# Int8 writes in place of a magic constant and clips, in the feed-forward quantisation of a ViT layer on Trainium2

## The chip, the cores and the metric

One Trainium2 chip, all 8 of its cores. Each core runs the same program on one image of a batch of 8, and the cores exchange nothing. The metric is the device time of the slowest core in microseconds (us), the median of the runs; less is better.

## What is computed

For each image: pixels are gathered along a Hilbert curve at three patch sizes and projected to 256 tokens of 192 features; then one attention block with 12 heads and its residual; then a feed-forward block with its residual. The change touches only the end of the feed-forward block, whose reference is

```python
q = jnp.clip(jnp.round(x / scale), qmin, qmax) * scale      # _fq
h = jnp.einsum('bsd,hd->bsh', x, _quant_weight(W1)) + b1    # 192 -> 768
h = jax.nn.gelu(h, approximate=False)
h = _fq(h, s_gelu, -128.0, 127.0)
y = jnp.einsum('bsh,dh->bsd', h, _quant_weight(W2)) + b2    # 768 -> 192
y = _fq(y, s_out, -128.0, 127.0)
h = h + y                                                   # the residual of the layer
```

So both the 768 features and the 192 outputs of a token are divided by a scale, rounded to a whole number and limited to -128 to 127.

## The kernel before, in words

The program of each engine is written out by hand. An engine runs its own instructions in order; semaphores are the only link between engines. The features lie transposed, as 6 tiles f = 0 to 5 of 128 features (partitions) by 256 tokens; the outputs as 2 tiles t = 0, 1 of 128 tokens by 192 features.

At the end of the layer TensorE multiplies the 6 tiles one after the other (`up`, L593 to L597, three float32 matmuls for a tile), and ScalarE takes each from PSUM through the Gelu (L751, into `gel`, float32). Then comes the quantisation of a tile in up to three steps, with float32 numbers throughout:

- step 0 multiplies by 1/scale and adds MAGIC = 1.5 * 2^23, which leaves a rounded number (into `rnd`, float32). GpSimd does it for tiles 1, 3 and 4 (`POOL_F`, L327), VectorE for 0 and 2 (L947), and for tile 5 ScalarE does the multiplication alone (L755);
- step 1, on VectorE, subtracts MAGIC and clips from below (L957); for tile 5 it adds and subtracts MAGIC (L951). It writes `qg`, bfloat16;
- step 2, on VectorE, clips from both sides, `qg` onto itself (L960).

The order of these 14 VectorE instructions is the list `QUANT_ORDER`; the semaphore `quant_step` counts them, and each step waits for the one before it on its tile. TensorE has started both output tiles with the bias (L604) and adds the six tiles' products in the order of the list's steps 2, waiting for each (L609, two bfloat16 matmuls for a tile, one for each output tile).

The two output tiles are scaled out of PSUM into `yb`, float32: tile 0 by VectorE (L963), tile 1 by ScalarE (L759). VectorE then rounds both with MAGIC (L967), clips both (L970), and multiplies by the scale and adds the residual `hid` (L973). SyncE waits for L973 of each tile and stores it (L262). The kernel ends when both stores have landed.

Of the kernel before, what the change touches and what calls it, by code (L numbers as in the profile page):

```python
# [18 lines left out]
U32 = mybir.dt.uint32  # L19
U16 = mybir.dt.uint16  # L20
U8 = mybir.dt.uint8
I32 = mybir.dt.int32
ALU = mybir.AluOpType
ACT = mybir.ActivationFunctionType
# [3 lines left out]
P = 128  # L28
# [3 lines left out]
D = 3 * E  # L32
# [47 lines left out]
def vit_layer(nc, a, out):  # L80
    with ExitStack() as ctx:
# [54 lines left out]
        u1A, u1D, u2 = ffn[:, F_A:F_A + HID], ffn[:, F_D:F_D + HID], ffn[:, F_2:F_ALL]  # L136
        w1A, w1D = sb("w1A", [P, HID], F32R), sb("w1D", [P, HID], F32R)
        w2q = sb("w2q", [P, FT, D], BF16)
        gel, rnd = sb("gel", [P, FT, N]), sb("rnd", [P, FT, N])
        qg = sb("qg", [P, FT, N], BF16)  # L140
        yb = sb("yb", [P, TT, D])
        busy = sb("busy", [P, 512], BF16)

        ps = ctx.enter_context(nc.psum_tensor("ps", [P, 8, 512], F32))
# [93 lines left out]
        hidb_ready, last_head_begun = sem("hid_with_bias"), sem("last_head_first_keys")  # L238
        absmax, scales_ready = sem("absmax"), sem("scales_ready")
        w_rounded, quantised = sem("ffn_rounded"), sem("ffn_quantised")  # L240
        quant_step, pool_rounded = sem("features_quantised_step"), sem("features_rounded_by_pool")
        last_scaled = sem("last_features_scaled")
        products_scale, bias_ready = sem("products_scale"), sem("output_bias_ready")
        y_scaled = [sem(f"output{t}_scaled") for t in range(TT)]
        y_step, y_ready, stored = sem("y_step"), sem("y_ready"), sem("stored")

        block = ctx.enter_context(nc.Block())

# [16 lines left out]
        @block.gpsimd  # L265
        def _(pool):
            gp = nc.gpsimd

            gp.memset(o2w[:], 0.0).then_inc(zeros, 1)
            gp.memset(spread[:].bitcast(F32), 0.0).then_inc(zeros, 1)  # L270

            gp.memset(V[:, :, :, DH:2 * DH], 1.0).then_inc(v_ones, 1)
            gp.memset(shift[:].bitcast(F32), 0.0).then_inc(zeros, 1)
            pool.wait_ge(zeros, 3)

            gp.memset(KK[0:E, :, 1, :].bitcast(F32), 0.0).then_inc(zeros, 1)
            pool.wait_ge(zeros, 4)
            pool.wait_ge(v_ones, 1)
            gp.memset(KK[E:P, :, 0, :].bitcast(F32), 0.0).then_inc(zeros, 1)
            gp.memset(wlD[E:P, :].bitcast(F32), 0.0).then_inc(zeros, 1)  # L280
            pool.wait_ge(zeros, 6)

            gp.memset(spread[HALF:HALF + 1, 1, 0, :, :, 3, 0:1].bitcast(F32), 1.0).then_inc(key_ones, 1)
            pool.wait_ge(loaded["cst"], 16)
            pool.wait_ge(key_ones, 1)
            pool.wait_ge(low0_cut, 1)
            for b in (5, 6, 9, 10):
                first, end = BATCH[b]
                gp.tensor_scalar(pick_row[:, first * P:end * P], low0[:, (first - FIRST0) * P:(end - FIRST0) * P],  # L289
                                 cst[:, C_ID_ROW:C_ID_ROW + 1], None, ALU.is_equal).then_inc(compared_by_pool, 1)  # L290
            pool.wait_ge(loaded["tok"], 16)
            gp.tensor_copy(id_r[:], ident).then_inc(id_r_ready, 1)
            cols = ident[:, 0:HALF].rearrange("p (ih d) -> p ih d", d=DH)
            for k, part, blocks in ((0, 0, Q_HIGH), (0, 1, Q_LOW), (1, 0, K_HIGH), (1, 1, K_LOW)):
                for b in blocks:
                    gp.tensor_copy(spread[0:HALF, k, part, :, :, b, :].rearrange("p i h d -> p (i h) d"),
                                   cols[0:HALF]).then_inc(spread_ready, 1)

            pool.wait_ge(loaded["qkv"], 16)
            rawA, rawD = qkv[:, Q_A:Q_A + 3 * D], qkv[:, Q_D:Q_D + 3 * D]  # L300
            pool.wait_ge(w_hi, 2)
            gp.tensor_tensor(wlA[:], rawA, whA[:].bitcast(F32), ALU.subtract).then_inc(w_split, 1)
            gp.tensor_tensor(wlD[0:E, :], rawD[0:E, :], whD[0:E, :].bitcast(F32), ALU.subtract).then_inc(w_split, 1)


            pool.wait_ge(scales_ready, 1)
            for u, k in ((u1A, INV1), (u1D, INV1), (u2, INV2)):
                gp.tensor_scalar(u, u, scal[:, k:k + 1], MAGIC, ALU.mult, ALU.add).then_inc(w_rounded, 1)  # L308
            for n, (u, w) in enumerate(((u1A, w1A[:]), (u1D, w1D[:]), (u2, w2q[:].rearrange("p f d -> p (f d)")))):
                pool.wait_ge(w_rounded, n + 1)  # L310
                gp.tensor_scalar(w, u, -MAGIC, 1.0, ALU.add, ALU.mult).then_inc(quantised, 1)
                if n == 0:

                    for t in range(TT):
                        read(pool, "v", t)
                        gp.tensor_tensor(V[:, t, :, 0:DH], V[:, t, :, 0:DH], qkv[:, Q_BV:Q_BV + D].rearrange(
                            "p (h d) -> p h d", h=HEADS), ALU.add).then_inc(values_ready, 1)

            for t in range(TT):
                read(pool, "h", t)  # L320
            pool.wait_ge(loaded["owt"], 16)
            gp.tensor_tensor(hidb[:], hid[:], owt[:, O_BO:O_BO + D].unsqueeze(1).to_broadcast([P, TT, D]),
                             ALU.add).then_inc(hidb_ready, 1)

            for f in POOL_F:
                read(pool, "up", f)
                gp.tensor_scalar(rnd[:, f, :], gel[:, f, :], scal[:, I_GELU:I_GELU + 1], MAGIC, ALU.mult,  # L327
                                 ALU.add).then_inc(pool_rounded, 1)

        @block.tensor  # L330
        def _(pe):
# [270 lines left out]

            for t in range(TT):
                mm(downs[t], ones[0:1, :], bs[:], start=True, stop=False)  # L604
            order = [f for f, step in QUANT_ORDER if step == 2]
            for n, f in enumerate(order):
                pe.wait_ge(quant_step, QUANT_ORDER.index((f, 2)) + 1)
                for t in range(TT):
                    last = mm(downs[t], qg[:, f, t * P:(t + 1) * P], w2q[:, f, :], start=False, stop=(n == FT - 1))  # L609
                    if n == FT - 1:  # L610
# [3 lines left out]
        def _(act):  # L614
# [134 lines left out]
            for f in range(FT):  # L749
# [1 line left out]
                free(nc.scalar.activation(gel[:, f, :], i[:, 0:N], ACT.Gelu, bias=owt[:, O_B1 + f:O_B1 + f + 1]),  # L751
                     "up", f)

            read(act, "up", FT - 1)
            nc.scalar.activation(rnd[:, FT - 1, :], gel[:, FT - 1, :], ACT.Copy,  # L755
                                 scale=scal[:, I_GELU:I_GELU + 1]).then_inc(last_scaled, 1)

            act.wait_ge(products_scale, 1)
            nc.scalar.activation(yb[:, 1, :], take(act, "down", 1)[:, 0:D], ACT.Copy,  # L759
                                 scale=scal[:, CS:CS + 1]).then_inc(y_scaled[1], 1)  # L760

        @block.vector
        def _(dve):
# [174 lines left out]
            lo_parts("y", YA, YB, YD, y_hi)  # L938


            made = {}
            for n, (f, stage) in enumerate(QUANT_ORDER):
                made[f, stage] = n + 1
                g, r = gel[:, f, :], rnd[:, f, :]
                if stage == 0:
                    read(dve, "up", f)
                    v.tensor_scalar(r, g, scal[:, I_GELU:I_GELU + 1], MAGIC, ALU.mult, ALU.add).then_inc(quant_step, 1)  # L947
                elif stage == 1 and f == FT - 1:

                    dve.wait_ge(last_scaled, 1)  # L950
                    v.tensor_scalar(qg[:, f, :], r, MAGIC, MAGIC, ALU.add, ALU.subtract).then_inc(quant_step, 1)  # L951
                elif stage == 1:
                    if f in POOL_F:
                        dve.wait_ge(pool_rounded, POOL_F.index(f) + 1)
                    else:
                        dve.wait_ge(quant_step, made[f, 0])
                    v.tensor_scalar(qg[:, f, :], r, MAGIC, NEG_CLIP, ALU.subtract, ALU.max).then_inc(quant_step, 1)  # L957
                else:
                    dve.wait_ge(quant_step, made[f, 1])
                    v.tensor_scalar(qg[:, f, :], qg[:, f, :], POS_CLIP, NEG_CLIP, ALU.min, ALU.max).then_inc(  # L960
                        quant_step, 1)

            v.tensor_scalar(yb[:, 0, :], take(dve, "down", 0)[:, 0:D], scal[:, CS:CS + 1], None, ALU.mult).then_inc(  # L963
                y_scaled[0], 1)
            for t in range(TT):
                dve.wait_ge(y_scaled[t], 1)
                v.tensor_scalar(yb[:, t, :], yb[:, t, :], MAGIC, MAGIC, ALU.add, ALU.subtract).then_inc(y_step, 1)  # L967
            for t in range(TT):
                dve.wait_ge(y_step, t + 1)
                v.tensor_scalar(yb[:, t, :], yb[:, t, :], NEG_CLIP, POS_CLIP, ALU.max, ALU.min).then_inc(y_step, 1)  # L970
            for t in range(TT):
                dve.wait_ge(y_step, TT + t + 1)
                v.scalar_tensor_tensor(yb[:, t, :], yb[:, t, :], scal[:, S_OUT:S_OUT + 1], hid[:, t, :], ALU.mult,  # L973
                                       ALU.add).then_inc(y_ready, 1)


POOL_F = (1, 3, 4)


QUANT_ORDER = ((0, 0), (0, 1), (2, 0), (0, 2), (1, 1), (2, 1), (1, 2), (2, 2), (3, 1), (3, 2), (4, 1), (5, 1), (4, 2),  # L980
               (5, 2))

CLOCK_START, CLOCK_NORM, CLOCK_NORM2 = 12, 10, 6

# [97 lines left out]
```

## Time and profile before

| | us |
|---|---|
| median of 3 runs (lowest, highest) | 68.89 (68.62, 68.90) |
| the profiled execution, its own time | 68.63 |
| its span on the slowest core (core 5) | 66.8 |
| spans of the 8 cores | 65.3 to 66.8 |
| busy in the span: TensorE, VectorE, ScalarE, GpSimd | 53.6, 43.0, 35.6, 27.1 |
| instructions: TensorE, VectorE, ScalarE, GpSimd | 423, 129, 91, 37 |

The span goes from the first to the last instruction of the slowest core; the 1.83 us between it and the execution's own time lie around it. All times of the trace below count from the start of the span. The names are PE for TensorE, PEld for its weight loads, DVE for VectorE, ACT for ScalarE, POOL for GpSimd, SP for SyncE.

### The profile page before, as it was taken

What the parts mean: (1) busy time and instruction counts of PE and PEld (TensorE: products, weight loads), DVE (VectorE), ACT (ScalarE), POOL (GpSimd) and SP (SyncE); (2) the same over time, 40 slices, a digit from 0 to 9 for tenths busy, and PEclk for the clock granted to TensorE, in tenths of its full rate; (3) what the DMA queues carried; (4) which work ended last, traced back from release to release, by engine and by line L of the source; (5) the groups of instructions that cost most, each with busy time, mean ns of one, the idle gap of its engine ahead of it and who ended that gap; (6) DMA issues with size and microseconds to landing.
All of it is one profiled execution on the core that took longest, in us unless ns stands there. A gap on an engine that the chain in (4) does not pass through costs nothing.

```text
span 66.8 us, 1237 instructions; the slowest of 8 cores (65.3 to 66.8 us)
## 1 busy us (share of the span) xinstructions
PE 53.6 (80%) x423; PEld 36.9 (55%) x423; DVE 43.0 (64%) x129; ACT 35.6 (53%) x91; POOL 27.1 (41%) x37
## 2 busy tenths in 40 slices
PE   1999874996949968599878999999699995999300
PEld 0331763976616345598858876865456723695100
DVE  3349989594533999935766665766327295589760
ACT  5122294334651880427773999766244879395200
POOL 6999499997293000000599079300000000055000
PEclk9999999999999999757999999999999999999995
DMA  0899999995000000000000000000000000000002
GB/s 0 236 286 279 365 321 364 348 245 189 0 0 0 0 5 5 0 10 0 0 0 0 0 0 0 0 0 10 0 0 0 0 0 0 0 0 0 0 20 98
DMA packets 1157, 4.64 MB, mean 69 GB/s; under 512 B 128, under 2 KB 384, under 8 KB 1024
## 3 DMA queue, kind: packets, MB, share of 16 engines
q1 hardware_dynamic: 1152, 4.58, 21.8%
q8 instruction: 3, 0.05, 0.3%
q14 instruction: 2, 0.02, 0.1%
HBM read 4.38 MB, written 0.20 MB: 69 GB/s over the span
## 4 chain that ended last, share of the span: by engine, by line
PE 47%; DVE 22%; ACT 9%; issue 6%; POOL 5%; DMA 5%; DVEq 1%; POOLq 0%; ACTq 0%
PE ps L489 6%; POOL pick_row L289 5%; PE ps L507 5%; DMA early<-in_cst 5%; PE ps L450 5%; PE ps L479 4%; PE ps L349 4%; DVE rawmax L822 3%; DVE pick_row L782 2%; PE ps L564 2%; ACT KK L615 2%; ACT gel L751 2%; PE ps L460 2%; DVE stats L828 2%; PE ps L381 2%
## 5 line engine op out<-in xcount | busy, mean ns | idle before, releaser
L337 PE MATMUL ps<-busy 128*128 128x512 bf16 x30 | 9.7, 480 | 1.4 <-DVE busy L772 1.4
L794 DVE COPY_PREDICATED ps<-upper,ps 128x96 f32<-128x96 int32 (+4 forms) x24 | 7.7, 323 | 3.1 <-PE ps L349 2.4
L327 POOL TENSOR_SCALAR rnd<-gel,scal 128x256 f32<-128x256 f32 x3 | 1.7, 586 | 17.0 <-ACT gel L751 16.8
L730 ACT ACTIVATE prob<-ps 128x512 f32<-128x512 f32 x11 | 6.0, 596 | 3.7 <-PE ps L489 3.7
L905 DVE TENSOR_REDUCE shift<-ps 128x2 fp32r<-128x512 f32 x12 | 7.7, 684 | 0.3 <-PE ps L479 0.3
L308 POOL TENSOR_SCALAR ffn<-ffn,scal 128x768 f32<-128x768 f32 (+1 forms) x3 | 3.0, 1020 | 11.8 <-DVE scal L895 11.8
L349 PE MATMUL ps<-xp,pick_row 128*128 128x96 bf16 x126 | 6.3, 206 | 1.7 <-POOL pick_row L289 1.1
L349 PEld LDWEIGHTS ps<-xp,pick_row 128*128 128x128 bf16 x126 | 5.6, 98 | 3.0 <-POOL pick_row L289 1.4
L289 POOL TENSOR_SCALAR pick_row<-low,early 128x512 bf16<-128x512 uint8 x4 | 6.7, 1683 | 0.8 <-DVE low L779 0.8
L337 PEld LDWEIGHTS ps<-busy 128*128 128x128 bf16 x30 | 3.3, 117 | 5.9 <-issue 3.0
L919 DVE TENSOR_TENSOR QS<-ps,Q 128x256 fp32r<-128x256 f32 x6 | 2.5, 423 | 3.9 <-PE ps L460 3.9
L489 PE MATMUL ps<-QS,KK 128*128 128x256 f32 x24 | 4.4, 304 | 0.8 <-DVE QS L919 0.8
L615 ACT ACTIVATE KK<-ps 64x256 fp32r<-64x256 f32 x12 | 4.5, 375 | 0.1
L479 PE MATMUL ps<-KK,Q 128*128 128x256 f32 x24 | 4.2, 296 | 0.2 <-ACT KK L615 0.2
L450 PE MATMUL ps<-HL,spread 96*128 96x256 f32 (+1 forms) x24 | 4.3, 317 | 0.0
L489 PEld LDWEIGHTS ps<-QS,KK 128*128 128x128 f32 x24 | 3.2, 188 | 1.7 <-DVE QS L919 1.7
L450 PEld LDWEIGHTS ps<-HL,spread 96*128 96x128 f32 (+1 forms) x24 | 3.8, 227 | 0.4 <-issue 0.4
L705 ACT ACTIVATE HL<-ps,qkv 96x256 fp32r<-96x256 f32 x4 | 1.7, 468 | 4.0 <-PE ps L438 4.0
L507 PE MATMUL ps<-prob,V 128*32 128x256 f32 x48 | 3.8, 388 | 0.0
L828 DVE BATCH_NORM_STATS2 stats<-ps 128x6 f32<-128x192 f32 x4 | 1.4, 366 | 3.1 <-PE ps L408 2.0
L479 PEld LDWEIGHTS ps<-KK,Q 128*128 128x128 f32 x24 | 3.2, 190 | 0.3 <-ACT KK L615 0.3
L822 DVE TENSOR_REDUCE rawmax<-ffn 128x1 f32<-128x1536 f32 (+1 forms) x2 | 3.1, 1550 | 0.0
(169 smaller groups left out, 122.3 us busy)
## 6 DMA issues: line engine op xcount, KB each, us to landing
ffn<-in_ffn SPq DMA_DIRECT2D x1, 1344.0 KB, 13.6
tok<-in_tok SPq DMA_DIRECT2D x1, 928.5 KB, 7.7
qkv<-in_qkv SPq DMA_DIRECT2D x1, 674.0 KB, 9.5
low<-in_low SPq DMA_DIRECT2D x1, 512.0 KB, 5.5
early<-in_cst SPq DMA_DIRECT2D x1, 432.0 KB, 3.4
owt<-in_owt SPq DMA_DIRECT2D x1, 388.0 KB, 13.8
out<-yb SPq DMA_DIRECT2D x2, 96.0 KB, 1.8
```

The lines of the kernel that those rows point to most:

```text
L289: gp.tensor_scalar(pick_row[:, first * P:end * P], low0[:, (first - FIRST0) * P:(end - FIRST0) * P], cst[:, C_ID_ROW:C_ID_ROW + 1], None, ...
L337: mm(ps[:, bank, :], busy[:, 0:P], busy[:], start=True, stop=True)
L349: last = mm(o[:, (n - first) * P:(n - first) * P + XW], pick_row[:, n * P:(n + 1) * P], xp[:, part, level * XW:(level + 1) * XW], start=(p ...
L450: last = mm(ok, spread[0:rows, k, part, i].rearrange("p h b d -> p (h b d)"), HL[0:rows, n, part, :], start=(part == 0), stop=(part == 1))
L479: last = mm(o[:, t * N:(t + 1) * N], Q1[:, s, t * P:(t + 1) * P], KK[:, s, j, :], start=True, stop=True)
L489: last = mm(o[:, t * N:(t + 1) * N], KK[:, s, j, t * P:(t + 1) * P], QS[:, s, :], start=True, stop=True)
L507: last = mm(ps[r, PV_BANK[g], 0:N], V[:, t, n, :], prob[:, n % 8, t, :], start=(t == 0), stop=(t == TT - 1))
L615: copy = lambda o, i: nc.scalar.activation(o, i, ACT.Copy)
L730: ins = nc.scalar.activation(prob[:, n % 8], i, ACT.Exp, scale=DH ** -0.5)
L794: ins = v.copy_predicated(i[:, :, 0:w], upper[:, level, first:end].unsqueeze(2).to_broadcast([P, end - first, w]), i[:, :, w:2 * w])
L822: v.tensor_reduce(rawmax[:, n:n + 1], weights, axis=AX.X, op=ALU.max, apply_absolute_value=True).then_inc(absmax, 1)
L905: free(v.tensor_reduce(shift[:, s % 2, :, c], i.rearrange("p (t k) -> p t k", t=TT), axis=AX.X, op=ALU.max, negate=True), "rows", s, j)
```

## The change

The rounding and the clipping are left to the conversion of a float32 result to int8. VectorE (tiles 0, 2, 4, 5) or GpSimd (tiles 1, 3) multiplies a tile by 1/scale and writes `gel8`, int8; VectorE copies that to `qg`, bfloat16. There are 10 VectorE instructions where there were 14, GpSimd has two tiles in place of three, ScalarE's step for tile 5 is gone, and TensorE takes the tiles in the order 0, 2, 1, 4, 3, 5. The outputs are scaled out of PSUM into `y8`, int8, and the last instruction of each tile reads `y8`; the rounding and the clipping between them are gone.

```diff
-        gel, rnd = sb("gel", [P, FT, N]), sb("rnd", [P, FT, N])
+        gel, gel8 = sb("gel", [P, FT, N]), sb("gel8", [P, FT, N], I8)
-        yb = sb("yb", [P, TT, D])
+        y8, yb = sb("y8", [P, TT, D], I8), sb("yb", [P, TT, D])
...
             for f in POOL_F:
                 read(pool, "up", f)
-                gp.tensor_scalar(rnd[:, f, :], gel[:, f, :], scal[:, I_GELU:I_GELU + 1], MAGIC, ALU.mult,
-                                 ALU.add).then_inc(pool_rounded, 1)
+                gp.tensor_scalar(gel8[:, f, :], gel[:, f, :], scal[:, I_GELU:I_GELU + 1], None,
+                                 ALU.mult).then_inc(in8_by_pool, 1)
...
-            order = [f for f, step in QUANT_ORDER if step == 2]
-            for n, f in enumerate(order):
-                pe.wait_ge(quant_step, QUANT_ORDER.index((f, 2)) + 1)
+            for n, f in enumerate(DOWN_ORDER):
+                pe.wait_ge(in_bf16, n + 1)
...
-            read(act, "up", FT - 1)
-            nc.scalar.activation(rnd[:, FT - 1, :], gel[:, FT - 1, :], ACT.Copy,
-                                 scale=scal[:, I_GELU:I_GELU + 1]).then_inc(last_scaled, 1)
-
             act.wait_ge(products_scale, 1)
-            nc.scalar.activation(yb[:, 1, :], take(act, "down", 1)[:, 0:D], ACT.Copy,
+            nc.scalar.activation(y8[:, 1, :], take(act, "down", 1)[:, 0:D], ACT.Copy,
                                  scale=scal[:, CS:CS + 1]).then_inc(y_scaled[1], 1)
...
-            made = {}
-            for n, (f, stage) in enumerate(QUANT_ORDER):
...
+            made = 0
+            for step, f in QUANT_STEPS:
+                if step == 0:
                     read(dve, "up", f)
-                    v.tensor_scalar(r, g, scal[:, I_GELU:I_GELU + 1], MAGIC, ALU.mult, ALU.add).then_inc(quant_step, 1)
...
+                    v.tensor_scalar(gel8[:, f, :], gel[:, f, :], scal[:, I_GELU:I_GELU + 1], None,
+                                    ALU.mult).then_inc(in8, 1)
+                    made += 1
+                else:
                     if f in POOL_F:
-                        dve.wait_ge(pool_rounded, POOL_F.index(f) + 1)
+                        dve.wait_ge(in8_by_pool, POOL_F.index(f) + 1)
                     else:
-                        dve.wait_ge(quant_step, made[f, 0])
-                    v.tensor_scalar(qg[:, f, :], r, MAGIC, NEG_CLIP, ALU.subtract, ALU.max).then_inc(quant_step, 1)
...
+                        dve.wait_ge(in8, made)
+                    v.tensor_copy(qg[:, f, :], gel8[:, f, :]).then_inc(in_bf16, 1)
+
+            v.tensor_scalar(y8[:, 0, :], take(dve, "down", 0)[:, 0:D], scal[:, CS:CS + 1], None, ALU.mult).then_inc(
                 y_scaled[0], 1)
             for t in range(TT):
                 dve.wait_ge(y_scaled[t], 1)
-                v.tensor_scalar(yb[:, t, :], yb[:, t, :], MAGIC, MAGIC, ALU.add, ALU.subtract).then_inc(y_step, 1)
-            for t in range(TT):
-                dve.wait_ge(y_step, t + 1)
-                v.tensor_scalar(yb[:, t, :], yb[:, t, :], NEG_CLIP, POS_CLIP, ALU.max, ALU.min).then_inc(y_step, 1)
-            for t in range(TT):
-                dve.wait_ge(y_step, TT + t + 1)
-                v.scalar_tensor_tensor(yb[:, t, :], yb[:, t, :], scal[:, S_OUT:S_OUT + 1], hid[:, t, :], ALU.mult,
+                v.scalar_tensor_tensor(yb[:, t, :], y8[:, t, :], scal[:, S_OUT:S_OUT + 1], hid[:, t, :], ALU.mult,
                                        ALU.add).then_inc(y_ready, 1)
...
-POOL_F = (1, 3, 4)
-
-
-QUANT_ORDER = ((0, 0), (0, 1), (2, 0), (0, 2), (1, 1), (2, 1), (1, 2), (2, 2), (3, 1), (3, 2), (4, 1), (5, 1), (4, 2),
-               (5, 2))
+POOL_F = (1, 3)
+
+
+QUANT_STEPS = ((0, 0), (1, 0), (0, 2), (1, 2), (1, 1), (0, 4), (1, 4), (1, 3), (0, 5), (1, 5))
+DOWN_ORDER = [f for step, f in QUANT_STEPS if step == 1]
```

In `QUANT_STEPS` an entry is (step, tile): step 0 scales, step 1 copies. `made` counts the step 0s that VectorE has issued, so each copy of a tile of its own waits for the scaling just before it.

## Rows read from the trace of the kernel before

**Rows 1.** Busy time by stretch: us, then each engine's busy us (x instructions), PEclk, DMA
```profile
core 5: us, PE busy (x) PEld busy (x) DVE busy (x) ACT busy (x) POOL busy (x), PEclk, DMA share, GB/s
59.40:60.70 1.30, 1.30 (x9) 0.94 (x7) 1.25 (x6) 1.27 (x5) 1.17 (x3) 1.00 0.00 0
60.70:62.60 1.90, 1.58 (x13) 0.76 (x12) 1.50 (x8) 0.35 (x1) 0.32 (x1) 1.00 0.00 0
62.60:64.20 1.60, 0.06 (x1) 0.00 (x0) 1.55 (x7) 0.42 (x1) 0.00 (x0) 1.00 0.00 0
```
**Rows 2.** The chain that ended last: start us, us, what
```profile
58.21 1.22 ACT gel L751 x3
59.45 0.44 DVE rnd L947
...
61.96 0.15 DVE qg L960
62.11 0.05 issue
62.15 0.43 PE ps L609 x3
...
62.61 0.43 DVE yb L963
```
**Rows 3.** Timeline of DVE, 58.7 to 62.2: start us, us, engine line op
```profile
58.72 0.35 DVE L947 TENSOR_SCALAR rnd<-gel,scal 128x256 f32<-128x256 f32 x1 [0.99 <-ACT gel L751]
59.10 0.29 DVE L957 TENSOR_SCALAR qg<-rnd 128x256 bf16<-128x256 f32 x1
59.45 0.44 DVE L947 TENSOR_SCALAR rnd<-gel,scal 128x256 f32<-128x256 f32 x1
59.94 0.28 DVE L957 TENSOR_SCALAR qg<-rnd 128x256 bf16<-128x256 f32 x1
60.14 0.48 DVE L957 TENSOR_SCALAR qg<-rnd 128x256 bf16<-128x256 f32 x1
60.55 0.21 DVE L960 TENSOR_SCALAR qg<-qg 128x256 bf16<-128x256 bf16 x1
60.68 0.42 DVE L960 TENSOR_SCALAR qg<-qg 128x256 bf16<-128x256 bf16 x1
...
61.47 0.28 DVE L957 TENSOR_SCALAR qg<-rnd 128x256 bf16<-128x256 f32 x1
61.67 0.29 DVE L951 TENSOR_SCALAR qg<-rnd 128x256 bf16<-128x256 f32 x1
...
62.01 0.22 DVE L960 TENSOR_SCALAR qg<-qg 128x256 bf16<-128x256 bf16 x1
```
**Rows 4.** Timeline of the end: the last output tiles and the stores
```profile
62.75 0.42 ACT L759 ACTIVATE yb<-ps,scal 128x192 f32<-128x192 f32 x1 [1.70 <-PE ps L609]
63.06 0.43 DVE L967 TENSOR_SCALAR yb<-yb 128x192 f32<-128x192 f32 x2
63.74 0.41 DVE L973 SCALAR_TENSOR_TENSOR yb<-yb,scal,hid 128x192 f32<-128x192 f32 x1
64.07 0.41 DVE L973 SCALAR_TENSOR_TENSOR yb<-yb,scal,hid 128x192 f32<-128x192 f32 x1
64.19 0.35 SPq L262 DMA_DIRECT2D out<-yb  x1
```
**Rows 5.** Timeline of POOL, and of ACT's last Gelu
```profile
59.15 0.59 POOL L327 TENSOR_SCALAR rnd<-gel,scal 128x256 f32<-128x256 f32 x1 [16.84 <-ACT gel L751]
59.88 0.61 POOL L327 TENSOR_SCALAR rnd<-gel,scal 128x256 f32<-128x256 f32 x1
60.46 0.56 POOL L327 TENSOR_SCALAR rnd<-gel,scal 128x256 f32<-128x256 f32 x1
60.00 0.51 ACT L751 ACTIVATE gel<-ps,owt 128x256 f32<-128x256 f32 x1
```
**Rows 6.** Groups by form: x count, busy us, mean ns
```profile
L782 DVE TENSOR_SCALAR pick_row<-low,early 128x1024 bf16<-128x1024 uint8 x1 | 0.7, 742 | 0.0
L862 DVE TENSOR_TENSOR YB<-ps,YA 128x256 fp32r<-128x256 f32 x1 | 0.4, 425 | 0.8 <-ACT YA L615 0.8
L289 POOL TENSOR_SCALAR pick_row<-low,early 128x512 bf16<-128x512 uint8 x4 | 6.7, 1683 | 0.8 <-DVE low L779 0.8
L311 POOL TENSOR_SCALAR w1A<-ffn 128x768 fp32r<-128x768 f32 x1 | 0.8, 840 | 0.0
L311 POOL TENSOR_SCALAR w2q<-ffn 128x1152 bf16<-128x1152 f32 x1 | 1.2, 1151 | 0.0
```
**Rows 7.** Timeline of PE: the bias of the outputs and the first product
```profile
60.46 0.32 PE L604 MATMUL ps<-bs,ones 1*128 1x192 f32 x1
60.71 0.26 PE L609 MATMUL ps<-w2q,qg 128*128 128x192 bf16 x1
```

More of the change, by code:

```diff
@@ L21 @@
 U8 = mybir.dt.uint8
+I8 = mybir.dt.int8
 I32 = mybir.dt.int32
@@ L240, in vit_layer @@
         w_rounded, quantised = sem("ffn_rounded"), sem("ffn_quantised")
-        quant_step, pool_rounded = sem("features_quantised_step"), sem("features_rounded_by_pool")
-        last_scaled = sem("last_features_scaled")
+        in8, in8_by_pool = sem("features_quantised"), sem("features_quantised_by_pool")
+        in_bf16 = sem("quantised_features_ready")
         products_scale, bias_ready = sem("products_scale"), sem("output_bias_ready")
         y_scaled = [sem(f"output{t}_scaled") for t in range(TT)]
-        y_step, y_ready, stored = sem("y_step"), sem("y_ready"), sem("stored")
+        y_ready, stored = sem("y_ready"), sem("stored")
         block = ctx.enter_context(nc.Block())
@@ L938, in _ @@
             lo_parts("y", YA, YB, YD, y_hi)
-            made = {}
-            for n, (f, stage) in enumerate(QUANT_ORDER):
-                made[f, stage] = n + 1
-                g, r = gel[:, f, :], rnd[:, f, :]
-                if stage == 0:
-                    read(dve, "up", f)
-                    v.tensor_scalar(r, g, scal[:, I_GELU:I_GELU + 1], MAGIC, ALU.mult, ALU.add).then_inc(quant_step, 1)
[L948 to L952, printed above, removed]
+            made = 0
+            for step, f in QUANT_STEPS:
+                if step == 0:
+                    read(dve, "up", f)
+                    v.tensor_scalar(gel8[:, f, :], gel[:, f, :], scal[:, I_GELU:I_GELU + 1], None,
+                                    ALU.mult).then_inc(in8, 1)
+                    made += 1
+                else:
                     if f in POOL_F:
-                        dve.wait_ge(pool_rounded, POOL_F.index(f) + 1)
+                        dve.wait_ge(in8_by_pool, POOL_F.index(f) + 1)
                     else:
-                        dve.wait_ge(quant_step, made[f, 0])
-                    v.tensor_scalar(qg[:, f, :], r, MAGIC, NEG_CLIP, ALU.subtract, ALU.max).then_inc(quant_step, 1)
[L958 to L963, printed above, removed]
+                        dve.wait_ge(in8, made)
+                    v.tensor_copy(qg[:, f, :], gel8[:, f, :]).then_inc(in_bf16, 1)
+            v.tensor_scalar(y8[:, 0, :], take(dve, "down", 0)[:, 0:D], scal[:, CS:CS + 1], None, ALU.mult).then_inc(
                 y_scaled[0], 1)
```

## The prediction

> **What bounds the kernel now.** I first read the busy time by stretch. From 60.70 to 62.60 VectorE is busy 1.50 of 1.90 us, from 62.60 to 64.20 it is busy 1.55 of 1.60 while the other engines do next to nothing [rows 1]. The chain of waits says the same: behind the Gelu of tile 2 it goes through VectorE's quantisation, touches TensorE for 0.43 us at 62.15 and is back on VectorE at 62.61 [rows 2]. So the end of this kernel is a queue of VectorE instructions, and each one removed there counts if nothing else comes late. For single durations I then read VectorE's timeline instruction by instruction [rows 3], the end's [rows 4] and the two feeding engines' [rows 5]. Nothing ahead of 58.7 is touched, and nothing behind the first issue of a store changes: I keep the distance from there to the end.
>
> Three things are to be seen in rows 3. (1) Starts lie closer than durations: 61.47 to 61.67 is 0.20 us though each takes 0.28, so an instruction that waits for nothing costs 0.20 in the queue. (2) One that waits for the instruction right before it starts 0.03 us after that one's end (58.72 + 0.35, then 59.10). (3) Three of them are stretched: 0.44 at 59.45 against 0.35 for the same line at 58.72, 0.48 at 60.14 against 0.28, and 0.42 at 60.68 against 0.21. GpSimd has three instructions in just this time [rows 5]. I take it that each GpSimd instruction stretches one VectorE instruction by 0.09 to 0.21 us.
>
> **The features, step by step.** The new list is scale 0, copy 0, scale 2, copy 2, copy 1, scale 4, copy 4, copy 3, scale 5, copy 5. A scaling reads what L947 reads and writes as many elements, so I take L947's 0.35. A copy I take as L957, 0.28, and 0.20 in the queue. The price of the two int8 sides isn't in the trace and is bounded below.
> - Scale 0 and copy 0 stand where L947 and L957 stood: 58.72 and 59.10. Scale 2 waits for the same Gelu and meets the same GpSimd instruction: 59.45, 0.44, to 59.89.
> - Copy 2 waits for it: 59.92. Copy 1 needs GpSimd's tile 1, done at 59.15 + 0.59 = 59.74 [rows 5], so it starts 0.20 later, at 60.12. One of the two meets GpSimd's second instruction (tile 3, 59.88 to 60.49), as at 60.14 in rows 3, where the next start was 0.41 later (60.55): scale 4 at 60.53. Its Gelu ended before the last one started at 60.00 plus what overlaps, well ahead.
> - Scale 4 ends 60.53 + 0.35 = 60.88; copy 4 at 60.91; copy 3 at 61.11 (its input is done at 60.49); scale 5 at 61.31 (the last Gelu ended at 60.00 + 0.51 = 60.51 [rows 5], so this new dependence of VectorE waits for nothing) to 61.66; copy 5 at 61.69 to 61.97.
> - Before, the last quantisation ended at 62.01 + 0.22 = 62.23 [rows 3]. Its first product had to let tile 4's two pass and ended at 62.59 for L963 at 62.61 [rows 2]. Now tile 3's products are long done, as copy 3 ends at 61.39 and a product starts 0.09 after another. Copy 5's product starts 0.05 later, at 62.02, takes 0.26 [rows 7] and ends at 62.28; the scaling of output tile 0 starts at 62.30 in place of 62.61.
>
> **0.31 us** saved, though four VectorE instructions are gone: the cheap ones went (L960, 0.13 in the queue: 60.55 to 60.68), two dearer scalings came in (tiles 4 and 5), and each of these is waited for.
>
> TensorE doesn't take over as the bound: the bias occupies it until the first product at 60.71 [rows 7], as before, and ten products behind it would be issued by 61.6. ScalarE's removed L755 had its result 0.6 us before its use: nothing. SyncE's waits are the same two.
>
> **The outputs.** L963's successor reads PSUM at the same width: 0.42. The last instruction of tile 0 then starts 0.03 later, 62.30 + 0.45 = 62.75; before it was 63.74 [rows 4]. Tile 1 follows 0.33 later, at 63.08. ScalarE's half comes 0.14 behind VectorE's as now (62.75 against 62.61), so 62.44 + 0.42 = 62.86: 0.22 of slack, and it hides a dearer int8 write of ScalarE up to that. The two rounding and two clipping instructions (63.06 to 63.74) are **0.68 us**, all on the path. L973 reads two tensors already, 0.41; I keep that with an int8 one.
>
> **Sum.** 63.74 - 62.75 = 0.99 us. The stores, the wait for them and the 1.83 us around the span stay. The profiled execution would go from 68.63 to 67.64. It lies 0.26 below the median of 68.89, so in the median's terms 67.90; I predict **67.9**.
>
> **The prices that no row shows.**
> - *VectorE reads int8:* the compare of 1,024 8-bit elements took 0.742 us, 0.72 ns an element with everything [rows 6]. A 256-element instruction at the slow rate of L862 takes 0.425, 1.7 ns an element. If an 8-bit source forced that rate, 1,024 could not be done in 0.74. I keep 0.28.
> - *VectorE writes int8:* between 0.35 and 0.35 + (0.425 - 0.285) = 0.49. Three scalings wait on the path (2, 4, 5), so 0 to 0.42 us. I take 0: the output type made no difference between float32 and bfloat16. The Trainium skill (VectorE: DVE Perf Modes, What auto-detection actually checks) lists for the mode with both ports only that source and destination lie in SBUF with fitting outer dimensions, and no type; by it the sum stands.
> - *GpSimd writes int8:* from 0.56 [rows 5], as float32, upwards. Its 8-bit *reads* are dear: 512 elements took 1.68 us on average, while 768 and 1,152 wider ones took 0.84 and 1.15 [rows 6], 0.81 ns an element and 0.22 fixed. The 8-bit row gives (1.68 - 0.22) / 512 = 2.9 ns an element, so 0.95 for 256 at that rate; the upper end is the whole 1.68. I take 0.59 (same operation, same shape), but up to 0.95 it costs nearly nothing: the second one would end at 59.15 + 2 x 0.95 = 61.05, and copy 3 starts at 61.11.
>
> **Rivals.**
> - *VectorE's int8 writes are slow:* + 0.42, 68.3. For: nothing in the trace shows one. Against: the 8-bit read was fast.
> - *GpSimd's int8 writes are the new wait (the other side):* copy 3 can't start before 59.15 + 2x + 0.06, and VectorE's queue is in order, so scale 5, copy 5 and all behind it stand still. It costs once x passes 0.95 and eats the whole gain at 59.21 + 2x = 61.11 + 0.99, x = 1.45. With 1.68 copy 3 starts at 62.57: + 1.46 - 0.99 = 0.47 slower, 69.4. Between (x of 1.0 to 1.4) 68.0 to 68.8. For: rows 6, the dear 8-bit read, and rounding and limiting may be work in software. Against: that read was also another operation (a comparison).
> - *The shared port excludes:* if VectorE and GpSimd could never work at a time, the two GpSimd instructions would add all their 1.18 us to VectorE's queue instead of the 0.09 and 0.20 I counted: + 0.89, 68.8. Against: the L957 at 59.94 lies wholly inside GpSimd's 59.88 to 60.49 and took its usual 0.28 [rows 3, 5]. The Trainium skill (Perfetto Trace Analysis, Optimizing Scalar/DVE Operations) says that a two-port VectorE operation holds the port they share as an exclusive lock and that moving work between them might not help; by that rule in full it would be this rival.
> - *More than I count:* fewer stretched instructions, copies cheaper than L957: 67.6.
> - *It doesn't do what it says:* an int8 write that needed a second instruction would be seen in the count; I see no reason for it.
>
> **How the numbers follow.** Forecast 0.58; slow VectorE writes 0.13; GpSimd in between 0.10, slow beyond break-even 0.08; port 0.03; better than counted 0.08. A measurement of this kernel tells from no change about 0.5%, 0.34 us. The forecast, the better case, most of the first rival and part of the in-between lie beyond that: 0.82 faster. The port, the rest of these two and part of the slow case: 0.12 the same. 0.06 slower. The range for 8 in 10 takes in the better case, 0.13 us of spread of runs, the slow VectorE writes and some of the in-between: 67.45 to 68.6.
>
> **What would show it.** Counts of 121 on VectorE, 90 on ScalarE, 36 on GpSimd. Scalings of 0.35 and copies of 0.28 (a write at the slow rate: 0.49); GpSimd's two at 0.6; the last copy ending 0.26 before where L960 ended; two VectorE instructions and ScalarE's between the last product and the stores, and 0.45 us from the start of the output scaling to that of the last step, where it was 1.13. It is wrong if VectorE idles ahead of copy 3 for GpSimd, if more than two instructions are stretched, or if the time behind the first store's issue grows.

## The result and the profile after

The changed kernel takes 68.23 us (median of 16 runs) beside 68.78 for the one before (16 runs). The ratio is 0.9888 (95% interval 0.9853 to 0.9923): faster by 1.1%, 0.77 us of 68.78. The forecast was faster by 0.99 us, to 67.9, ratio 0.986. The medians are those of all runs, while the ratio compares only the runs in the chip's faster state, so it isn't the medians' quotient. VectorE has 121 instructions, ScalarE 90 and GpSimd 36, as expected.

The spans of two profiled executions differ for other reasons as well (66.8 before, 66.7 after), so I measure inside the stretch that changed, from the start of the first Gelu: 58.21 before, 58.94 after. That start lies anywhere from 56.8 to 58.2 on the eight cores before and from 56.8 to 58.9 after, but the two distances used below, to the output scaling and to the first store's issue, are the same on all eight cores, before and after, to 0.01 us. The views leave out the numbers of names: `gel8` is printed as `gel`, `y8` as `y`. VectorE's timeline after the change, instruction by instruction:

```profile
59.45 0.35 DVE L943 TENSOR_SCALAR gel<-gel,scal 128x256 int8<-128x256 f32 x1 [0.98 <-ACT gel L752]
59.84 0.29 DVE L951 CAST qg<-gel 128x256 bf16<-128x256 int8 x1
60.18 0.44 DVE L943 TENSOR_SCALAR gel<-gel,scal 128x256 int8<-128x256 f32 x1
60.65 0.42 DVE L951 CAST qg<-gel 128x256 bf16<-128x256 int8 x1
61.00 0.27 DVE L951 CAST qg<-gel 128x256 bf16<-128x256 int8 x1
61.19 0.48 DVE L943 TENSOR_SCALAR gel<-gel,scal 128x256 int8<-128x256 f32 x1
61.70 0.42 DVE L951 CAST qg<-gel 128x256 bf16<-128x256 int8 x1
62.05 0.27 DVE L951 CAST qg<-gel 128x256 bf16<-128x256 int8 x1
62.24 0.34 DVE L943 TENSOR_SCALAR gel<-gel,scal 128x256 int8<-128x256 f32 x1
62.62 0.29 DVE L951 CAST qg<-gel 128x256 bf16<-128x256 int8 x1
63.26 0.42 DVE L953 TENSOR_SCALAR y<-ps,scal 128x192 int8<-128x192 f32 x1 [0.35 <-PE ps L610]
63.71 0.42 DVE L957 SCALAR_TENSOR_TENSOR yb<-y,scal,hid 128x192 f32<-128x192 int8 x1
```

GpSimd's and ScalarE's in the same stretch, and the first store:

```profile
59.88 1.04 POOL L329 TENSOR_SCALAR gel<-gel,scal 128x256 int8<-128x256 f32 x1 [16.82 <-ACT gel L752]
60.92 1.06 POOL L329 TENSOR_SCALAR gel<-gel,scal 128x256 int8<-128x256 f32 x1
63.40 0.42 ACT L756 ACTIVATE y<-ps,scal 128x192 int8<-128x192 f32 x1 [2.16 <-PE ps L610]
64.16 0.35 SPq L264 DMA_DIRECT2D out<-yb  x1
```

Read them in two halves. **The outputs:** the scaling starts at 63.26, the last step at 63.71, 0.45 later; before it was 62.61 and 63.74 [rows 2, 4], 1.13. So 0.68 us are gone, as forecast. **The features:** from the first Gelu to the output scaling it is 63.26 - 58.94 = 4.32 us, before 62.61 - 58.21 = 4.40 [rows 2]. That is 0.08, where I had 0.31. To the first store's issue it is 5.22 in place of 64.19 - 58.21 = 5.98 [rows 4]: 0.76 us, as large as the measured gain (its interval is 0.53 to 1.01 us). From the first store's issue to the end of the span it is 2.6 us before and 2.5 after, so that part did not grow.

What went missing is in the third to seventh row. Int8 on VectorE costs nothing more (0.35 and 0.29 where nothing disturbs). But four instructions are stretched (0.44, 0.42, 0.48, 0.42) where I had counted two, and GpSimd's two instructions take 1.04 and 1.06 in place of 0.59 and 0.61 [rows 5]. Copy 3 starts at 62.05, 0.07 behind the end of GpSimd's tile 3 (60.92 + 1.06 = 61.98). VectorE isn't idle ahead of it, as copy 4 is stretched until 62.12. But an unstretched copy 4 would have let copy 3 go at 61.70 + 0.20 = 61.90, when its input wasn't there yet: GpSimd's end bounds it either way.

### The profile page after: what moved, and what is told of

It reads as the page before. It is cut to its first block, busy times and chain, and to the rows that moved or that the text cites. A ratio compares the mean times of both kernels' runs of the same rounds, so it can differ in the third digit from the quotient of the medians.

```text
span 66.7 us, 1227 instructions; the slowest of 8 cores (64.6 to 66.7 us)
## 1 busy us (share of the span) xinstructions
PE 52.4 (79%) x423; PEld 36.0 (54%) x423; DVE 42.7 (64%) x121; ACT 34.9 (52%) x90; POOL 27.5 (41%) x36
## 3 DMA queue, kind: packets, MB, share of 16 engines
q1 hardware_dynamic: 1152, 4.58, 23.7%
## 4 chain that ended last, share of the span: by engine, by line
PE 50%; DVE 14%; DMA 11%; ACT 9%; POOL 5%; issue 4%; SPq 1%; DVEq 0%; POOLq 0%; ACTq 0%
DMA low<-in_low 11%; PE ps L491 6%; POOL pick_row L291 5%; PE ps L339 5%; PE ps L509 5%; PE ps L481 4%; PE ps L351 4%; PE ps L452 3%; DVE qg L951 2%; DVE rawmax L819 2%; PE ps L566 2%; PE ps L410 2%; ACT KK L616 2%; ACT gel L752 2%; DVE gel L943 2%
## 5 line engine op out<-in xcount | busy, mean ns | idle before, releaser
L339 PE MATMUL ps<-busy 128*128 128x512 bf16 x30 | 10.4, 509 | 1.4 <-DVE busy L769 1.4
L329 POOL TENSOR_SCALAR gel<-gel,scal 128x256 int8<-128x256 f32 x2 | 2.1, 1051 | 16.8 <-ACT gel L752 16.8
L452 PE MATMUL ps<-HL,spread 96*128 96x256 f32 (+1 forms) x24 | 3.8, 288 | 0.0
L452 PEld LDWEIGHTS ps<-HL,spread 96*128 96x128 f32 (+1 forms) x24 | 3.2, 190 | 0.4 <-issue 0.4
```

Of the source, the lines that this page charges most:

```text
L339: mm(ps[:, bank, :], busy[:, 0:P], busy[:], start=True, stop=True)
L452: last = mm(ok, spread[0:rows, k, part, i].rearrange("p h b d -> p (h b d)"), HL[0:rows, n, part, :], start=(part == 0), stop=(part == 1))
```

## The experiments

All are read with the same two distances, taken from each one's trace; ratios are against the kernel before. e5 and e6 were run once each, for their traces.

| kernel | first Gelu to output scaling, us | to first store's issue, us | ratio (95% interval) |
|---|---|---|---|
| before | 4.40 | 5.98 | 1 |
| the change | 4.32 | 5.22 | 0.9888 (0.9853 to 0.9923) |
| e1 outputs only | 4.40 | 5.30 | 0.9891 (0.9839 to 0.9943) |
| e2 features only | 4.32 | 5.89 | 0.9970 (0.9930 to 1.0010) |
| e3 GpSimd's tiles in float32 | 4.15 | 5.05 | 0.9846 (0.9798 to 0.9893) |
| e4 VectorE scales all, spread order | 3.87 | 4.77 | 0.9769 (0.9702 to 0.9836) |
| e5 GpSimd writes int16 | 4.18 | 5.08 | one run |
| e6 GpSimd's float32 four times as long | 5.37 | 6.27 | one run |
| e7 VectorE scales all, paired order | 4.49 | 5.39 | 0.9953 (0.9908 to 0.9999) |
| e8 ScalarE scales tile 5 | 3.92 | 4.82 | 0.9866 (0.9804 to 0.9928) |
| e9 the change in a spread order | 4.15 | 5.05 | 0.9837 (0.9787 to 0.9887) |
| e10 e4 with ScalarE's tile 5 | 3.62 | 4.52 | 0.9815 (0.9769 to 0.9861) |
| e11 e4 in int16 | 3.62 | 4.52 | 0.9780 (0.9717 to 0.9843) |
| e12 e11 with an earlier bias | 3.50 | 4.40 | 0.9873 (0.9783 to 0.9963) |

### The two halves alone: e1, e2

In e1 the feature code is the one before and the outputs are the change's; e2 is the reverse, the change with these lines put back.

```diff
# e1, on the kernel before
-            v.tensor_scalar(yb[:, 0, :], take(dve, "down", 0)[:, 0:D], ...
+            v.tensor_scalar(y8[:, 0, :], take(dve, "down", 0)[:, 0:D], ...
-                v.tensor_scalar(yb[:, t, :], yb[:, t, :], MAGIC, MAGIC, ALU.add, ALU.subtract).then_inc(y_step, 1)
-                v.tensor_scalar(yb[:, t, :], yb[:, t, :], NEG_CLIP, POS_CLIP, ALU.max, ALU.min).then_inc(y_step, 1)
-                v.scalar_tensor_tensor(yb[:, t, :], yb[:, t, :], ...
+                v.scalar_tensor_tensor(yb[:, t, :], y8[:, t, :], ...
```

e1: 

> Only the outputs are written as int8; the features are quantised as before the change. From the start of the first Gelu to the start of the output scaling it is 4.40 us before and 4.32 after the change; to the start of the last step 5.53 and 4.77. Theory: the two rounding and two clipping instructions of the outputs were all on the path and the features gave next to nothing. Then here 4.40 and 4.85, and the time falls by 0.68 us, ratio 0.990. Rival: the gain came from both parts, and the outputs alone give half of it: ratio 0.994.

e2: 

> Only the features are written as int8; the outputs are rounded and clipped as before the change. Theory: 4.32 us from the first Gelu to the output scaling and 5.45 to the last step, 0.08 less than before, ratio 0.999, which can't be told from 1. Rival, my prediction's term of 0.31 us: 4.09 and 5.22, ratio 0.9955.

e1 has 4.40, the last step 0.45 behind it and the store at 5.30, ratio 0.9891; e2 has 4.32 and 5.89, ratio 0.9970 with 1 in its interval. The outputs are worth 0.68 us, the features 0.08. The rival that each gave half, and my 0.31 for the features, don't fit the distances; the ratios alone would not tell them apart (0.994 and 0.9955 lie inside the intervals).

### What stretches VectorE, and what makes GpSimd slow: e3, e5, e6

```diff
# e3, on the change: GpSimd, and VectorE's step 1 for tiles 1 and 3
-                gp.tensor_scalar(gel8[:, f, :], gel[:, f, :], scal[:, I_GELU:I_GELU + 1], None, ALU.mult)
+                gp.tensor_scalar(rnd[:, f, :], gel[:, f, :], scal[:, I_GELU:I_GELU + 1], MAGIC, ALU.mult, ALU.add)
-                    v.tensor_copy(qg[:, f, :], gel8[:, f, :])
+                    v.tensor_scalar(qg[:, f, :], rnd[:, f, :], MAGIC, POS_CLIP, ALU.subtract, ALU.min)
# e5, on the change
-                gp.tensor_scalar(gel8[:, f, :], ...
+                gp.tensor_scalar(gel16[:, f, :], ...
# e6, on e3
-                gp.tensor_scalar(rnd[:, f, :], gel[:, f, :], ...
+                gp.tensor_scalar(rnd[:, f, :, :], gel[:, f, :].unsqueeze(1).to_broadcast([P, 4, N]), ...
```

e3: 

> As after the change, but GpSimd's tiles 1 and 3 go the old way: GpSimd multiplies and adds MAGIC in float32, and VectorE's copy of them is replaced by subtracting MAGIC and limiting to 127 (the lower limit of -128, which these numbers never come near, is left out for these two tiles). Same number of instructions, same order. Theory A: how many VectorE instructions are stretched goes with how long GpSimd is busy, and its int8 write of 1.05 us in place of 0.59 is what made it four instead of two. Then GpSimd takes 0.59 and 0.61, is done 2.3 us after the first Gelu began, copy 4 takes 0.28 to 0.29 and not 0.42, and the output scaling starts 4.1 us after the first Gelu, ratio 0.985. Theory B: VectorE's own int8 instructions are the ones that are stretched, whatever GpSimd writes: scaling 4 at 0.48 and copy 4 at 0.42 stay, and it is 4.3 us, ratio 0.989.

In e3 GpSimd takes 0.59 and 0.61 again, and VectorE has two stretched instructions, scaling 2 at 0.44 and the step that stands for copy 1 at 0.49; its own int8 scaling 4 and copy 4 are back to normal:

```profile
60.10 0.49 DVE L952 TENSOR_SCALAR qg<-rnd 128x256 bf16<-128x256 f32 x1
60.52 0.33 DVE L943 TENSOR_SCALAR gel<-gel,scal 128x256 int8<-128x256 f32 x1
60.88 0.29 DVE L955 CAST qg<-gel 128x256 bf16<-128x256 int8 x1
```

The output scaling starts at 4.15. Theory B, that VectorE's int8 instructions are stretched by themselves, falls. The 0.17 between 4.32 and 4.15 is what GpSimd's int8 write costs the change.

e5: 

> As after the change, but GpSimd writes its two tiles as int16 (no limit at 127 or -128 is applied to these two), and VectorE copies them from there. What makes GpSimd's write dear? If it is the conversion to a whole number, int16 costs 1.05 us as int8 does. If it is the 8-bit element, it costs 0.59 as float32 does. In the first case four VectorE instructions are stretched again and the output scaling starts 4.3 us after the first Gelu; in the second it is 4.15 as with float32, and less if the copy from 16 bits is shorter than 0.28.

Groups by form of e5 (count, busy us, mean ns):

```profile
L331 POOL TENSOR_SCALAR gel<-gel,scal 128x256 int16<-128x256 f32 x2 | 2.0, 1016 | 16.8 <-ACT gel L754 16.8
L954 DVE CAST qg<-gel 128x256 bf16<-128x256 int16 x2 | 0.4, 208 | 0.0
```

So it isn't the 8-bit element: writing int16 costs GpSimd 1.02 us, nearly as int8 does (1.05). Nor is it any element narrower than float32: 1,152 elements written as bfloat16 took 1.15 us [rows 6]. The price goes with the conversion to a whole number, or with another property that both integer writes share. The same four instructions are stretched (0.44, 0.42, 0.48, 0.42). That it is still 4.18 comes from VectorE's side: a copy from int16 takes 0.21 and 0.13 in the queue, 0.07 less than from int8, two times.

e6: 

> As the kernel in which GpSimd's two tiles go through float32 with MAGIC, but GpSimd writes each of them four times side by side (1,024 elements read and written for 256), which by the 0.81 us for 1,000 more elements of its other instructions takes about 1.05 us, as long as the int8 write of 256. VectorE uses the first of the four. Theory A, the stretching goes with the time for which GpSimd is busy: four stretched VectorE instructions again (scaling 2, copy 2, scaling 4, copy 4 at 0.42 to 0.49), 4.3 us from the first Gelu to the output scaling. Rival, it is the int8 write of GpSimd that disturbs: two or three are stretched as with the short float32 one, 4.15.

Neither came. GpSimd and VectorE in e6:

```profile
59.05 1.23 POOL L329 TENSOR_SCALAR rnd<-gel,scal 128x1024 f32<-128x1024 f32 x1 [16.82 <-ACT gel L752]
60.27 1.14 POOL L329 TENSOR_SCALAR rnd<-gel,scal 128x1024 f32<-128x1024 f32 x1
```

```profile
59.34 1.09 DVE L943 TENSOR_SCALAR gel<-gel,scal 128x256 int8<-128x256 f32 x1
60.46 1.09 DVE L955 CAST qg<-gel 128x256 bf16<-128x256 int8 x1
```

Only two VectorE instructions are stretched, but to 1.09 us each, and each ends just behind GpSimd's: at 60.43 behind 60.28, at 61.55 behind 61.41. With that in view, the kernel before reads the same way: 0.44 at 59.45 ends 0.15 behind GpSimd's first, 0.48 at 60.14 ends 0.13 behind its second, 0.42 at 60.68 ends 0.08 behind its third [rows 3, 5]. **One VectorE instruction is held until GpSimd's float32 instruction is done.** Which one it is can be read too: what VectorE had finished within 0.35 us of GpSimd's start was left alone (0.28 at 59.94 ended 0.34 behind the start at 59.88 [rows 3, 5]), and what was still running then was held.

The integer instructions hold one to their end as well. After the change copy 2 ends at 60.65 + 0.42 = 61.07, 0.15 behind GpSimd's first (60.92), and copy 4 at 62.12, 0.14 behind its second (61.98); in e5, e8 and e9 the distance is 0.15 each time. But each of them stretches a second one besides, scaling 2 by 0.09 and scaling 4 by 0.13, and these end 0.30 and 0.31 ahead of GpSimd's end. So VectorE gets work done in between and is not held for the whole 1.05 us.

Summed over what the undisturbed ones take (0.35, 0.28, 0.21), the stretching is 0.09 + 0.20 + 0.21 = 0.50 before, 0.09 + 0.14 + 0.13 + 0.14 = 0.50 after, 0.09 + 0.20 = 0.29 in e3, and 0.74 + 0.81 = 1.55 in e6. So theory A, busy time alone, falls as well: 2.10 us of GpSimd's time (1.04 + 1.06) cost 0.50 in the integer form, 2.37 us (1.23 + 1.14) cost 1.55 in the other. Why the integer form lets VectorE through in between is not settled; nothing here shows how it uses what the two engines share.

### Order, and who scales which tile: e4, e7, e8, e9

```diff
# e4 (and e7), on the change
-POOL_F = (1, 3)
+POOL_F = ()
-QUANT_STEPS = ((0, 0), (1, 0), (0, 2), (1, 2), (1, 1), (0, 4), (1, 4), (1, 3), (0, 5), (1, 5))
+QUANT_STEPS = ((0, 0), (1, 0), (0, 1), (0, 2), (1, 1), (0, 3), (1, 2), (0, 4), (1, 3), (0, 5), (1, 4), (1, 5))   # e4
+QUANT_STEPS = ((0, 0), (1, 0), (0, 1), (1, 1), (0, 2), (1, 2), (0, 3), (1, 3), (0, 4), (1, 4), (0, 5), (1, 5))   # e7
# e9, GpSimd as in the change
+QUANT_STEPS = ((0, 0), (1, 0), (0, 2), (1, 2), (0, 4), (1, 1), (0, 5), (1, 4), (1, 3), (1, 5))
# e8, on the change: ScalarE, (0, 5) leaves VectorE's list
+            nc.scalar.activation(gel8[:, FT - 1, :], gel[:, FT - 1, :], ACT.Copy,
+                                 scale=scal[:, I_GELU:I_GELU + 1]).then_inc(in8_by_scalar, 1)
```

Where a copy no longer stands right behind its scaling (e4, e7, e9), it waits for the scaling of its own tile, `made[f]` in place of `made`.

e4: 

> As after the change, but VectorE scales tiles 1 and 3 too, so GpSimd has nothing here; the order is scale 0, copy 0, scale 1, scale 2, copy 1, scale 3, copy 2, scale 4, copy 3, scale 5, copy 4, copy 5, so that nearly no copy waits for the scaling just before it. 12 VectorE instructions in place of 10. Theory A: without GpSimd nothing is stretched: scalings 0.35, copies 0.27 to 0.29, a scaling that nothing waits for costs some 0.27 in the queue and a copy 0.20, and the output scaling starts 3.9 us after the first Gelu, earlier than after the change (4.32) though VectorE does more. Theory B: VectorE's int8 instructions are stretched by themselves, and with 12 of them it is 4.5 us or more, slower than after the change.

Twelve VectorE instructions in place of ten, and the output scaling is 0.45 us earlier than after the change, at 3.87 (expected 3.9). Not one is stretched, and the queue runs at 0.26 for a scaling and 0.20 for a copy:

```profile
60.20 0.28 DVE L952 CAST qg<-gel 128x256 bf16<-128x256 int8 x1
60.40 0.34 DVE L943 TENSOR_SCALAR gel<-gel,scal 128x256 int8<-128x256 f32 x1
60.67 0.28 DVE L952 CAST qg<-gel 128x256 bf16<-128x256 int8 x1
60.87 0.34 DVE L943 TENSOR_SCALAR gel<-gel,scal 128x256 int8<-128x256 f32 x1
```

e7: 

> All six tiles scaled by VectorE, but each copy right behind its scaling, which it waits for. The kernel with the spread order took 3.87 us from the first Gelu to the output scaling. A scaling that is waited for costs 0.38 us in the queue and one that isn't 0.26, so here the last copy starts at 0.51 + 5 x 0.59 + 0.38 = 3.85 and the output scaling at 4.48: slower than after the change (4.32), without any stretched instruction. That would say that order is worth 0.6 us here and GpSimd's absence alone makes nothing faster. Rival: the order costs little and it stays below 4.1.

4.49 where 4.48 was expected. Each scaling that the next instruction waits for costs 0.38 in the queue in place of 0.26:

```profile
60.11 0.35 DVE L943 TENSOR_SCALAR gel<-gel,scal 128x256 int8<-128x256 f32 x1
60.50 0.29 DVE L952 CAST qg<-gel 128x256 bf16<-128x256 int8 x1
60.71 0.35 DVE L943 TENSOR_SCALAR gel<-gel,scal 128x256 int8<-128x256 f32 x1
```

The instructions are those of e4, none is stretched, and it is 0.62 us later: the order is worth 0.62 us here, and taking GpSimd's tiles back without it would leave the kernel slower than the change (4.49 against 4.32).

e9: 

> The engines and the instructions of the change, but VectorE's order is scale 0, copy 0, scale 2, copy 2, scale 4, copy 1, scale 5, copy 4, copy 3, copy 5: copies 4 and 5 no longer stand right behind the scalings that they wait for. GpSimd's two int8 instructions run from 0.94 to 3.03 us after the first Gelu began, as after the change. Theory: a waited-for scaling costs 0.38 in the queue and another 0.26, two of them are spared, and every second instruction beside GpSimd stays stretched by about 0.13: copy 5 ends at 3.65 to 3.75, the output scaling starts at 4.05, ratio 0.984. Rival: copy 3 waits for GpSimd, or more are stretched, and it is 4.2 or more.

4.15, 0.17 better than the change in its own order, and 0.10 short of what was expected: with GpSimd at work scaling 4 took 0.55 and scaling 5 took 0.47.

```profile
60.40 0.55 DVE L943 TENSOR_SCALAR gel<-gel,scal 128x256 int8<-128x256 f32 x1
60.87 0.28 DVE L952 CAST qg<-gel 128x256 bf16<-128x256 int8 x1
61.08 0.47 DVE L943 TENSOR_SCALAR gel<-gel,scal 128x256 int8<-128x256 f32 x1
```

It isn't every second instruction that is stretched, as I had assumed: here scaling 2, copy 2 and scaling 4 are in a row, then copy 1 isn't and scaling 5 is. Order and stretching aren't independent: an instruction moved into GpSimd's time can be stretched there.

e8: 

> As after the change, but ScalarE does the scaling of tile 5 again, now written as int8. My prediction priced ScalarE's removed instruction at nothing. Theory: its removal put a scaling of 0.38 us into VectorE's queue. Then ScalarE's takes 0.51 and ends 2.84 us after the first Gelu began, copy 5 starts right behind copy 3 at 3.3 in place of 3.68, and the output scaling at 3.95 in place of 4.32; ratio 0.983. Rival: TensorE's products or GpSimd's tile 3 are late next, and it is 4.2 or more.

ScalarE's scaling ran from 2.33 to 2.84 us after the first Gelu; copy 5 started at 3.29 right behind copy 3 and the output scaling at 3.92 (expected 3.95). ScalarE is idle there after the change, so the scaling of tile 5 that the change moved to VectorE costs it 0.40 us.

### What bounds it next: e10, e11, e12

e10 is e4 with e8's edit. e11 is e4 with `gel8` an int16 tile and the limit in the scaling. e12 puts one bias matmul of e11 into the loop of the first products:

```diff
# e11, on e4
-                    v.tensor_scalar(gel8[:, f, :], gel[:, f, :], scal[:, I_GELU:I_GELU + 1], None,
-                                    ALU.mult)
+                    v.tensor_scalar(gel8[:, f, :], gel[:, f, :], scal[:, I_GELU:I_GELU + 1], POS_CLIP,
+                                    ALU.mult, ALU.min)
# e12, on e11
                 mm(o, w1A[:, w], YB[:], start=False, stop=False)
+                if f == 0:
+                    bias()
                 read(pe, "yD")
```

e10: 

> The fastest so far (all tiles scaled by VectorE in the spread order, 3.87 us) with tile 5 scaled by ScalarE. VectorE's last copy could then start at 2.97 and end at 3.25. Theory: TensorE is the bound next, since the bias holds it until 2.50 us after the first Gelu began and ten products of 0.09 lie ahead of tile 5's: these start at 3.40 and the output scaling at 3.69, ratio 0.975. Rival: TensorE isn't late, and it is 3.6.

e11: 

> All tiles scaled by VectorE in the spread order, but written as int16 with an upper limit of 127 in the same instruction (the lower limit of -128, which these numbers never come near, is left out). A copy from int16 took 0.21 us and 0.13 in the queue, against 0.28 and 0.20 from int8. Copy 5 could end at 3.06. Theory: TensorE is the bound, as in the kernel with ScalarE's tile 5: 3.69, ratio 0.975.

e12: 

> The int16 kernel, and the bias of output tile 0 is multiplied in the 0.4 us in which TensorE waits for the low parts of the first tile, instead of behind the six tiles. If TensorE is the bound, its products start 0.35 us earlier, at 2.15, VectorE's last copy (end 3.06) is the bound again, and the output scaling starts at 3.44, ratio 0.971. If TensorE was not the bound it stays where the int16 kernel without this was.

e10's last copy ends at 3.25 and e11's at 3.12, yet both start the output scaling at 3.62. In both TensorE works through all twelve products without a wait, here in e11:

```profile
61.10 0.32 PE L607 MATMUL ps<-bs,ones 1*128 1x192 f32 x1
61.35 1.16 PE L611 MATMUL ps<-w2q,qg 128*128 128x192 bf16 x12
```

They start at 2.50 behind the bias, one each (1.16 - 0.26) / 11 = 0.08 us; I had used 0.09, hence 3.69. TensorE is the bound there. In e12 the products were early enough and VectorE's last copy bounded again (3.50), but the gap that I wanted to fill was not one: the first tile's third product came 0.83 us behind its second,

```profile
58.37 0.39 PE L606 MATMUL ps<-YB,w1A 128*128 128x256 f32 x1
59.20 0.39 PE L610 MATMUL ps<-YD,w1D 128*128 128x256 f32 x1
```

where before it was 0.44 (57.34 and 57.78 in the timeline of the kernel before), and for 0.39 of these TensorE was at work on the second. 0.39 us lost ahead of the first Gelu, 0.12 won behind it: e12 is slower than e11 by distance, and its ratio of 0.9873 points the same way, though the two intervals overlap. Its slowest core doesn't show all: on cores 1 and 2 TensorE's granted clock was 0.50 from 58 to 60 us (its lower level, 1.2 GHz), after TensorE had been busy for over 0.9 us of each us from 55 to 57, and the output scaling started at 4.80 and 4.66. Why the clock fell there is open.

e4 and e11 are the fastest (0.977 and 0.978; their intervals overlap with e10's, so the runs do not rank these three). By distance e10 and e11 are 0.25 us ahead of e4. e4 keeps both limits, while e11 leaves the lower one out.

## Why the prediction was right, and where not

- **The bound, and what the end consists of: held.** The gain in the stretch, 5.98 - 5.22 = 0.76 us, agrees with the measured 0.77.
- **The outputs, 0.68: held**, in the change and alone in e1. ScalarE's int8 write took 0.42, as a float32 one did, so its slack was not needed.
- **Int8 on VectorE at no price: held.** 0.34 to 0.35 for a scaling and 0.27 to 0.29 for a copy. The rival of slow writes falls. My own reason was weak: the float32 and bfloat16 writes that I compared, L947 and L957, are different operations (0.35 and 0.28). The condition that I took from the Trainium skill (VectorE: DVE Perf Modes, What auto-detection actually checks), source and destination in SBUF, agrees with these rows.
- **The features, 0.31: the term that was mis-sized; it measured 0.08.** The step that failed is the reading that each GpSimd instruction stretches one VectorE instruction, applied to the two that now write int8. With these at 1.05 us each, four are stretched, 0.50 us in all as before the change. I had 0.29; the missing 0.23 is this 0.21 and 0.02 more, mostly between the last copy and the output scaling (0.64 for 0.61). That "more than two instructions are stretched" was one of my own signs of being wrong, and it came. e3 shows the cause: with GpSimd's two in float32, only two are stretched and the term comes to 4.40 - 4.15 = 0.25. The total came near all the same because the larger term, the outputs, was right.
- **GpSimd's int8 write: taken at 0.59, measured 1.05.** That was above the 0.95 of the 8-bit row, and below the break-even of 1.45. It cost 0.17 (e3). This is the rival "GpSimd in between", to which I gave 0.10: its rule that copy 3 can't start before 59.15 + 2x + 0.06 gives 61.31 with x = 1.05, 3.10 behind the first Gelu, and copy 3 started 3.11 behind it. By that rule the time would have been 0.20 above the forecast, 68.1. What I had not seen is what fills the time: VectorE doesn't stand idle for GpSimd, its instructions beside it get longer.
- **The rival of the excluding port** came true in neither extreme. Copy 1 took its usual 0.27 at 61.00, inside GpSimd's 60.92 to 61.98, so VectorE isn't shut out for as long as GpSimd works. But in e6 VectorE's instructions are held for 0.74 and 0.81 us until GpSimd's are done, and copies 2 and 4 after the change end 0.15 behind GpSimd's as well. The Trainium skill's sentence (Perfetto Trace Analysis, Optimizing Scalar/DVE Operations) that moving work between these two might not help is borne out by e4: taking GpSimd's tiles back gained time once the order was right, 3.87 against e9's 4.15, both in a spread order. In the paired order it lost time (e7, 4.49 against 4.32).
- **ScalarE's removed instruction at nothing: true of its removal, but not of what replaced it.** I counted the new scaling on VectorE in the features' sum and didn't set its 0.38 against the idle ScalarE; e8 puts a price of 0.40 on it.

## What to carry to other kernels

Count an instruction in a queue by the distance to the next start, not by its duration: here an instruction cost 0.13, 0.20, 0.26 or, when waited for at once, 0.38, and the order of twelve of them (e4 against e7, 0.62 us) was worth more than having four fewer in the features (0.08 us). When work on a second engine gets longer, ask what it does to the first one beside it, even if nobody waits for it. And clips after a rounding trick are worth replacing where they stand alone at the end (0.68 us), much less where other steps of the same queue take their place.

## What was not expected of the hardware

- GpSimd writes 256 float32 results a partition as int8 or int16 in 1.05 and 1.02 us, as float32 in 0.59; VectorE's int8 write costs the same as its float32 one (0.35), ScalarE's too (0.42 for 192 elements out of PSUM).
- A VectorE instruction that is still running 0.35 us behind the start of a float32 one of GpSimd was held until 0.08 to 0.15 us behind that one's end, up to 0.81 us longer than alone (e6). Beside an integer-writing one of 1.05 us, one VectorE instruction was held to its end in the same way and another was longer besides, each by 0.09 to 0.20 us.
- VectorE copies 256 elements from int16 to bfloat16 in 0.21 us, from int8 in 0.28.
